# Attention and mixture-of-experts layer on one core: the value products of a step in one block instead of two, and four kinds of small operations at other places

## The chip, the cores and the metric

The kernel runs on one core of a Trainium2 chip. Times are device microseconds of one launch. PE is TensorE (matmuls), DVE is VectorE, ACT is ScalarE, POOL is GpSimd, SP is SyncE (here it only issues DMAs).

## What is computed

Four batches of 256 query rows attend to 512 context rows each, with 16 heads of 8 values; then a feed-forward part with eight experts of which two are used, and one shared one. Cut to what matters:

```python
q = layernorm(x).reshape(4, 256, 16, 8)                     # k and v are both ctx
energy = einsum('nqhd,nkhd->nhqk', q, ctx)                  # (4, 16, 256, 512)
energy = where(mask == 0, -1e20, energy)
attn = softmax(energy / sqrt(8), axis=3)
x = x + einsum('nhqk,nkhd->nqhd', attn, ctx).reshape(4, 256, 128) @ W_out.T + b_out
h = layernorm(x)
scores = softmax(h @ gate_w.T)                              # top 2 of 8 by scores + bias
x = x + sum_e mlp_e(h) * combine[:, e] + mlp_shared(h)
```

## The kernel before

Each engine has its own program, written out by hand; the order in which code stands is the order in which the engine works, and semaphores hold the engines together. Nothing is scheduled by a compiler.

The attention part is a loop over 16 steps n (four batches b = n // 4 times four groups of four heads, g = n % 4), and in each step over four tiles u. A tile is 128 context rows by 256 queries by 4 heads. For each tile TensorE does, in this order:

- `max_unit`, twice (L1163): the scores in the other orientation, queries in the partitions. VectorE reads each such unit (`row_max`, L859) and takes the maximum over the context rows. These units run seven tiles ahead (`LOOK`), so at tile 0 of step n TensorE issues the last unit pair of step n + 1.
- `scores` (L1204), in between, and `masked` (L1218), which adds the mask by a matmul with the identity. Then ScalarE takes the exponential (L528). TensorE may start on tile u + 2 only when the exponential of tile u is done, as `scores_free` waits for it ahead of the tile's units.

The maxima go through GpSimd (`shift_parts`, L695 to L701), which splits them in three bf16 parts, back to TensorE (operation "shift", L1113, four transposes), and ScalarE copies them into the stationary rows of the next step (L465). The next step's scores have their maximum taken off so.

The probabilities of step n - 1 are multiplied by the values during step n (`values`, L1233, fp32, into bank `PVB`). The function is called for the tiles that the table `VALUES_AT` gives: tiles 0 and 1 behind tile 0 of step n, tiles 2 and 3 behind tile 1. ScalarE copies the product (`pv_copy`, L472), TensorE turns it at tile 3 (`transpose_out`, L1242), and VectorE divides by the sums (`normalize`, L868 and L872).

Small operations stand at fixed places, given by `misc_ops(n, u, place)`; place "a" is ahead of the values at that tile, "b" behind them. They are "shift" and "turn" (the queries of the next batch), "oT" (the attention output turned), "wout" (output product; VectorE adds the residual, L878, and takes the statistics, L816 and L819, which GpSimd takes up in `deviation`, L614), "xT" (the normalised row turned, L1127), "gate" (the gate product, L1133, copied by VectorE, L883) and "cwT". The last four go with the batch before. ScalarE and VectorE follow the same table with the parts they do.

The units and the small operations share three PSUM banks in rotation (`RING`). `settle` notes for each operation what held its bank earlier, and `taken` makes TensorE wait until that has been read: an operation waits for the reader of the one three places ahead.

`HIGH_AT` gives the tiles behind which ScalarE casts one expert's weights (`w_high`, L501); GpSimd subtracts the cast part in the steps of `LOW_AT` (`w_low`, L726). After step 15 comes the feed-forward part (`h1`, `h3`, `down`, all L1248), with no place touched by the change.

Of the kernel before, what the change touches and what calls it, by code (L numbers as in the profile page):

```python
# [30 lines left out]
B, SQ, D, SK = 4, 256, 128, 512  # L31
# [4 lines left out]
KT = SK // P  # L36
# [74 lines left out]
def build(nc, x, ctxT, ctx, mask, maskT, wo, bo, gateT, gbias, ffn, cst, idb, outT, comb):  # L111
    with ExitStack() as st:
# [44 lines left out]
        oT = xhat[1][:].rearrange("p t d -> p (t d)")  # L157
# [112 lines left out]
        def misc_ops(n, u, place):  # L270
            b, g = divmod(n, GROUPS)
            at = (g, u, place)
            ops = []
            if (u, place) == (1 if n else 2, "b") and n + 1 < STEPS:
                ops.append(("shift", n + 1))
            if b + 1 < B:
                ops += {(1, 3, "b"): [("turn", 2 * b + 2)]}.get(at, [])
            if b:
                ops += {(1, 0, "b"): [("oT", b - 1)], (1, 1, "a"): [("wout", b - 1)], (2, 0, "b"): [("xT", b - 1)],
                        (2, 3, "a"): [("gate", b - 1)]}.get(at, [])  # L280
            if (n, u, place) == CWT0:
                ops.append(("cwT", 0))
            return ops
# [3 lines left out]
        CWT0 = (GROUPS * 3 + 3, 0, "b")  # L287
        MASKS_AT = [(1, 0), (3, 0), (7, 0)]
        TURNED_AT = [(2, 0), (6, 0), (10, 0)]
        VALUES_AT = {0: (0, 1), 1: (2, 3)}  # L290
        TURN_AT = 3
        HIGH_AT = [(2, 3), (4, 3), (6, 3), (8, 3), (10, 3), (12, 3)]
        LOW_AT = [3, 5, 7, 9, 11, 13]
        misc_all = [("turn", 0), ("turn", 1), ("shift", 0)]
        for n in range(STEPS):
# [138 lines left out]
        def _(act):  # L434
# [33 lines left out]
            def pv_copy(n):  # L468
                act.wait_ge(pv_ok, n + 1)
                if n:  # L470
                    act.wait_ge(pvt_ok, n)
                nc.scalar.copy(pv_sb[:], ps[:, PVB, 0:SQ]).then_inc(pv_copied, 1)  # L472
# [49 lines left out]
            for n in range(STEPS):  # L522
                for u in range(KT):
# [7 lines left out]
                    for op in misc_ops(n, u, "a"):  # L531
                        misc_use(*op)
                    if u == max(VALUES_AT) and n:
                        pv_copy(n - 1)
                    for op in misc_ops(n, u, "b"):
                        misc_use(*op)
                    if (n, u) == ROUTE0:
                        route_exp(0)
                    if (n, u) in HIGH_AT:
                        w_high(HIGH_AT.index((n, u)))  # L540

# [534 lines left out]
        def _(pe):  # L1076
# [223 lines left out]
            for n in range(STEPS):  # L1300
                for u in range(KT):
                    if (n, u) == (STEPS - 1, 0):
                        taken(holder[MAXB])
                        taken(holder[MAXB + 1])
                        h1(0)
                    if u == TURN_AT and n:
                        transpose_out(n - 1)
                    scores_free(n, u)
                    if (n, u) == (0, 0):
                        for c in range(CG):  # L1310
                            scores(n, u, c)
                        masked(n, u)
                    if n == 0 and u < TURN_AT:
                        fill(3)
                    own = units(n, u)
                    for c in range(CG):
                        if own:
                            max_unit(own[c])
                        if (n, u) != (0, 0):
                            scores(n, u, 1 - c)  # L1320
                    if (n, u) != (0, 0):
                        masked(n, u)
                    if (n, u) == (0, TURN_AT):
                        fill(3)
                    for op in misc_ops(n, u, "a"):
                        misc_op(*op)
                    if u in VALUES_AT and n:
                        values(n - 1, VALUES_AT[u])
                    for op in misc_ops(n, u, "b"):
                        misc_op(*op)  # L1330

# [101 lines left out]
```

## Time and profile before

| | |
|---|---|
| median of 3 runs | 213.38 us (213.32 to 213.52) |
| the profiled execution | 213.18 us |
| its span in the trace | 211.4 us |
| TensorE busy (granted clock 1.0 in all 40 slices) | 197.4 us, 93% |
| VectorE busy | 163.8 us, 77% |
| ScalarE busy | 143.3 us, 68% |
| GpSimd busy | 131.9 us, 62% |

The span is what the trace covers from the first to the last instruction; the 1.8 us between it and the execution's time lie around it. Busy shares are means over a start, the attention steps and the feed-forward part. In the trace every fp32 matmul stands as two records, so the 16 records of one value half are 8 matmuls.

### The profile page before, as it was taken

What the parts mean: (1) busy time and instruction counts of PE and PEld (TensorE: products, weight loads), DVE (VectorE), ACT (ScalarE), POOL (GpSimd) and SP (SyncE); (2) the same over time, 40 slices, a digit from 0 to 9 for tenths busy, and PEclk for the clock granted to TensorE, in tenths of its full rate; (3) what the DMA queues carried; (4) which work ended last, traced back from release to release, by engine and by line L of the source; (5) the groups of instructions that cost most, each with busy time, mean ns of one, the idle gap of its engine ahead of it and who ended that gap; (6) DMA issues with size and microseconds to landing.
All of it is one profiled execution on the core that took longest, in us unless ns stands there. A gap on an engine that the chain in (4) does not pass through costs nothing.

```text
span 211.4 us, 5559 instructions
## 1 busy us (share of the span) xinstructions
PE 197.4 (93%) x2142; PEld 125.1 (59%) x2142; DVE 163.8 (77%) x420; ACT 143.3 (68%) x178; POOL 131.9 (62%) x219
## 2 busy tenths in 40 slices
PE   1899899999999999999999999999899999999992
PEld 1564345454545545555555546788688888888871
DVE  5999988989898898987899600787976557758673
ACT  4773678978788878887888778466744554655541
POOL 6067897798898968937318500697606656477640
PEclk9999999999999999999999999999999999999999
DMA  6735999635058420240000005030004512321003
GB/s 171 255 97 94 279 316 232 179 88 177 3 70 247 111 78 3 53 126 6 0 3 3 0 18 196 18 92 7 2 14 140 176 51 78 120 70 58 0 0 99
DMA packets 18122, 19.70 MB, mean 93 GB/s; under 512 B 4720, under 2 KB 12720, under 8 KB 18096
## 3 DMA queue, kind: packets, MB, share of 16 engines
q1 hardware_dynamic: 17488, 18.95, 32.3%
q10 hardware_dynamic: 608, 0.39, 0.7%
q8 instruction: 17, 0.28, 0.5%
q14 instruction: 9, 0.07, 0.1%
HBM read 14.59 MB, written 0.56 MB: 72 GB/s over the span
## 4 chain that ended last, share of the span: by engine, by line
PE 52%; DVE 22%; POOL 14%; issue 5%; ACT 4%; DMA 2%; POOLq 0%; DVEq 0%; ACTq 0%
PE ps L1248 29%; DVE junk L859 12%; PE ps L1233 8%; PE ps L1163 5%; PE ps L1204 3%; PE ps L1218 3%; POOL xhat L626 2%; PE ps L1113 2%; POOL w_p L726 2%; DMA vN<-in_ctx 2%; POOL q_wide L695 1%; DVE g_p L1025 1%; POOL q_wide L663 1%; DVE prob L1020 1%; POOL q_wide L665 1%
## 5 line engine op out<-in xcount | busy, mean ns | idle before, releaser
L859 DVE CUSTOM_DVE_ANT_0 junk<-ps,mask_b 128x512 bf16<-128x512 f32 x128 | 81.5, 686 | 8.5 <-PE ps L1163 8.4
L528 ACT ACTIVATE prob<-ps 128x1024 f32<-128x1024 f32 x64 | 65.4, 1024 | 16.5 <-PE ps L1218 14.7
L791 POOL TENSOR_TENSOR prob<-prob 128x512 f32<-128x512 f32 x32 | 44.6, 1414 | 37.7 <-ACT prob L546 28.2
L1163 PE MATMUL ps<-k_st,q_st 51*64 51x512 bf16 x256 | 41.7, 392 | 2.3 <-DVE rmax L859 0.8
L1248 PE MATMUL ps<-xn_p,w_p 128*128 128x512 f32 x168 | 42.8, 398 | 0.0
L1204 PE MATMUL ps<-q_st,k_st 51*64 51x256 bf16 x512 | 41.1, 278 | 0.0
L1248 PEld LDWEIGHTS ps<-xn_p,w_p 128*128 128x128 f32 x168 | 30.8, 188 | 6.9 <-issue 0.4
L1233 PE MATMUL ps<-prob,v_st 128*32 128x256 f32 x512 | 34.1, 385 | 0.2 <-ACT prob L528 0.2
L546 ACT ACTIVATE prob<-ps 128x1024 f32<-128x1024 f32 x17 | 17.5, 1029 | 16.7 <-PE ps L1248 12.4
L1163 PEld LDWEIGHTS ps<-k_st,q_st 51*64 51x64 bf16 x256 | 13.6, 104 | 20.3 <-issue 10.6
L1218 PE MATMUL ps<-mask_t,identb 64*64 64x512 bf16 x128 | 24.7, 378 | 0.0
L1218 PE MATMUL ps<-mask_s,identb 64*64 64x512 bf16 x128 | 24.7, 377 | 0.0
L1233 PEld LDWEIGHTS ps<-prob,v_st 128*32 128x32 f32 x512 | 13.4, 109 | 15.0 <-issue 7.7
L1204 PEld LDWEIGHTS ps<-q_st,k_st 51*64 51x64 bf16 x512 | 16.0, 105 | 1.7 <-issue 1.3
L695 POOL CAST q_wide<-rmax 128x8 bf16<-128x8 f32 x16 | 5.7, 354 | 18.0 <-DVE rmax L859 18.0
L1020 DVE TENSOR_TENSOR ps<-prob,ps 128x1024 f32<-128x1024 f32 x11 | 13.5, 1227 | 2.9 <-POOL prob L791 2.5
L1273 PE MATMUL ps<-identb 128*128 128x256 bf16 x48 | 8.8, 323 | 4.5 <-DMA identb<-in_idb 4.5
L1218 PEld LDWEIGHTS ps<-mask_s,identb 64*64 64x64 bf16 x128 | 12.5, 106 | 0.0
L1218 PEld LDWEIGHTS ps<-mask_t,identb 64*64 64x64 bf16 x128 | 12.2, 106 | 0.0
L1248 PE MATMUL ps<-xn_p,k_st 128*128 128x512 f32 x48 | 12.1, 395 | 0.0
L1248 PE MATMUL ps<-k_st,w_p 128*128 128x512 f32 x42 | 11.1, 400 | 0.8 <-DVE k_st L1025 0.8
L465 ACT COPY q_st<-ps 128x512 bf16<-128x512 bf16 x16 | 9.4, 585 | 3.7 <-PE ps L1113 3.5
(139 smaller groups left out, 327.0 us busy)
## 6 DMA issues: line engine op xcount, KB each, us to landing
prob<-comb_dram SPq DMA_DIRECT2D x16, 256.0 KB, 3.2
w_raw<-in_ffn SPq DMA_DIRECT2D x9, 384.0 KB, 3.3
k_st<-k_part SPq DMA_DIRECT2D x36, 64.0 KB
mask_i<-in_mask SPq DMA_DIRECT2D x4, 512.0 KB, 5.4
mask_ti<-in_maskT SPq DMA_DIRECT2D x4, 512.0 KB, 6.1
mask_s<-mask_t SPq DMA_DIRECT2D x8, 128.0 KB, 2.9
vN<-in_ctx SPq DMA_DIRECT2D x1, 768.0 KB, 8.5
kT<-in_ctxT SPq DMA_DIRECT2D x1, 512.0 KB, 8.7
```

Source lines behind the costliest of these rows:

```text
L465: nc.scalar.copy(q_st[b][:, 2 * g:2 * g + 2, :].rearrange("p r q -> p (r q)"), ps[:, home["shift", n], 0:SQ].bitcast(BF16)).then_inc(shift ...
L528: nc.scalar.activation(prob[n % 2][:, u].rearrange("p j q -> p (j q)"), ps[:, bank:bank + 2, :].rearrange("p a q -> p (a q)"), ACT.Exp, sc ...
L546: nc.scalar.activation(sil[v % 2], ps[:, H1(v):H1(v) + MT, :].rearrange("p m t -> p (m t)"), ACT.Silu).then_inc(sil_ok, 1)
L791: G.tensor_tensor(own, own, cb[k % 3], ALU.mult).then_inc(scaled_ok, 1)
L859: V.tensor_tensor_reduce(out=junk[:, (CG * tile + c) % 3, :], in0=ps[:, max_bank(n, w, c), :], in1=mask_b[:, QT * b + t, :], scale=1.0, sc ...
L1020: V.tensor_tensor(product(v), sil[v % 2], ps[:, bank:bank + MT, :].rearrange("p m t -> p (m t)"), ALU.mult).then_inc(gat_ok, 1)
L1163: ins = T.matmul(ps[half:half + RG, max_bank(n, w, c), :], rows(q_st, b, c)[:, 2 * g + i, P * t + half:P * t + half + RG], rows(k_st, b, c ...
L1204: T.matmul(ps[half:half + RG, 2 * (u % 2) + c, SQ * i:SQ * (i + 1)], rows(k_st, b, c)[:, 2 * g + i, P * u + half:P * u + half + RG], rows( ...
L1218: ins = T.matmul(ps[half:half + RG, 2 * (u % 2) + c, :].rearrange("p (i q) -> p i q", i=2), identb[RG * c:RG * (c + 1), 0, RG * c:RG * (c ...
L1233: ins = T.matmul(ps[32 * j:32 * j + 32, PVB, 0:SQ], v_st[:, n % GROUPS, u, j, :], prob[n % 2][:, u, j, :], start=(u == 0), stop=(u == KT - 1),
L1248: ins = T.matmul(ps[:, bank, :], lhs[a], rhs[b], start=start and k == 0, stop=stop and k == 2, skip_group_check=True)
L1273: T.matmul(ps[:, PVB, 0:2 * P], identb[:, 0, :], identb[:].rearrange("p a b -> p (a b)"), start=True, stop=True)
```

## The change

Two tables and the places in `misc_ops` are changed, and one call is split.

- `VALUES_AT`: the value products of all four tiles of step n - 1 stand behind tile 0 of step n. They are issued by two calls, so that only the last tile's waits for the last exponential. ScalarE's `pv_copy` stands behind exponential 0 instead of exponential 1, as its place is `max(VALUES_AT)`.
- The shift keeps its place behind tile 1; the values that stood between that tile's masks and the shift are gone (in steps 5, 9 and 13 "wout" still stands there).
- "xT" moves from behind tile 0 to behind tile 2 of the group-2 steps (6, 10, 14). "gate" moves from tile 3 of those steps to behind tile 0 of the next step (7 and 11), behind the values; for step 14 it stays.
- `HIGH_AT`: the six casts of ScalarE move from tile 3 to tile 0 of the same steps.

```diff
@@ misc_ops
             if b:
-                ops += {(1, 0, "b"): [("oT", b - 1)], (1, 1, "a"): [("wout", b - 1)], (2, 0, "b"): [("xT", b - 1)],
-                        (2, 3, "a"): [("gate", b - 1)]}.get(at, [])
+                ops += {(1, 0, "b"): [("oT", b - 1)], (1, 1, "a"): [("wout", b - 1)], (2, 2, "b"): [("xT", b - 1)],
+                        ((3, 0, "b") if b < B - 1 else (2, 3, "a")): [("gate", b - 1)]}.get(at, [])
@@ tables
-        VALUES_AT = {0: (0, 1), 1: (2, 3)}
+        VALUES_AT = {0: range(KT)}
         TURN_AT = 3
-        HIGH_AT = [(2, 3), (4, 3), (6, 3), (8, 3), (10, 3), (12, 3)]
+        HIGH_AT = [(2, 0), (4, 0), (6, 0), (8, 0), (10, 0), (12, 0)]
@@ TensorE's loop
                     if u in VALUES_AT and n:
-                        values(n - 1, VALUES_AT[u])
+                        values(n - 1, VALUES_AT[u][:-1])
+                        values(n - 1, VALUES_AT[u][-1:])
```

TensorE's order in step 1, from the masks of tile 0 to the shift, before (L1163 are the units, L1204 the scores, L1218 the masks, L1233 the values, L1113 the shift):

```order
L1218 MATMUL ps<-mask_t,identb 64x512
L1233 MATMUL ps<-prob,v_st 32x256 x8
L1163 MATMUL ps<-k_st,q_st 64x512 x2
L1204 MATMUL ps<-q_st,k_st 64x256 x4
L1163 MATMUL ps<-k_st,q_st 64x512 x2
L1204 MATMUL ps<-q_st,k_st 64x256 x4
L1218 MATMUL ps<-mask_t,identb 64x512
L1218 MATMUL ps<-mask_s,identb 64x512 x2
L1218 MATMUL ps<-mask_t,identb 64x512
L1233 MATMUL ps<-prob,v_st 32x256 x8
L1113 MATMUL ps<-identb,q_wide 128x128 x4
```

and in the changed kernel:

```order
L1218 MATMUL ps<-mask_t,identb 64x512
L1233 MATMUL ps<-prob,v_st 32x256 x16
L1163 MATMUL ps<-k_st,q_st 64x512 x2
L1204 MATMUL ps<-q_st,k_st 64x256 x4
L1163 MATMUL ps<-k_st,q_st 64x512 x2
L1204 MATMUL ps<-q_st,k_st 64x256 x4
L1218 MATMUL ps<-mask_t,identb 64x512
L1218 MATMUL ps<-mask_s,identb 64x512 x2
L1218 MATMUL ps<-mask_t,identb 64x512
L1113 MATMUL ps<-identb,q_wide 128x128 x4
```

The second half of the values has moved up, ahead of tile 1, and nothing stands between that tile's masks and the shift.

TensorE's order from the end of tile 3 of step 6 into step 7, before, with the gate product at L1133:

```order
L1133 MATMUL ps<-gate_sb,xn 128x8 x2
L1163 MATMUL ps<-k_st,q_st 64x512 x2
L1204 MATMUL ps<-q_st,k_st 64x256 x4
L1163 MATMUL ps<-k_st,q_st 64x512 x2
L1204 MATMUL ps<-q_st,k_st 64x256 x4
L1218 MATMUL ps<-mask_t,identb 64x512
L1218 MATMUL ps<-mask_s,identb 64x512 x2
L1218 MATMUL ps<-mask_t,identb 64x512
L1233 MATMUL ps<-prob,v_st 32x256 x8
```

and in the changed kernel:

```order
L1218 MATMUL ps<-mask_s,identb 64x512 x2
L1218 MATMUL ps<-mask_t,identb 64x512
L1233 MATMUL ps<-prob,v_st 32x256 x16
L1133 MATMUL ps<-gate_sb,xn 128x8 x2
L1163 MATMUL ps<-k_st,q_st 64x512 x2
L1204 MATMUL ps<-q_st,k_st 64x256 x4
```

The gate product has moved behind the values of step 7, ahead of tile 1; the transposes of xT (L1127) stood ahead of tile 1 of step 6 and stand behind its tile 2 now.

ScalarE's order in step 2, from exponential 0, before (L528 exponentials, L472 the copy of the products, L465 the shift's copy, L501 the weight cast):

```order
L528 ACTIVATE prob<-ps 128x1024 x2
L472 COPY pv_sb<-ps 128x256
L465 COPY q_st<-ps 128x512
L528 ACTIVATE prob<-ps 128x1024 x2
L501 CAST w_p_0<-w_raw 128x768
```

and in the changed kernel:

```order
L528 ACTIVATE prob<-ps 128x1024
L472 COPY pv_sb<-ps 128x256
L501 CAST w_p_0<-w_raw 128x768
L528 ACTIVATE prob<-ps 128x1024
L465 COPY q_st<-ps 128x512
```

The copy of the products has moved ahead of the exponential of tile 1, and the cast stands behind it; the shift's copy has stayed behind that exponential.

## Rows read from the trace of the kernel before

The times in the timelines are microseconds from the span's start.

**Rows 1.** The page: busy time of each engine over the span.

```profile
PE 197.4 (93%) x2142; PEld 125.1 (59%) x2142; DVE 163.8 (77%) x420; ACT 143.3 (68%) x178; POOL 131.9 (62%) x219
```

**Rows 2.** Busy time by step: window, length, engines (instructions), clock, DMA share, GB/s.

```profile
33.27:39.36 6.09, 6.06 (x106) 3.08 (x103) 5.40 (x18) 5.17 (x8) 4.69 (x13) 1.00 0.98 186
39.36:45.97 6.61, 6.11 (x106) 3.09 (x103) 5.92 (x20) 5.66 (x8) 5.72 (x10) 1.00 0.49 122
...
52.18:67.45 15.27, 14.68 (x228) 8.00 (x224) 13.90 (x46) 12.77 (x18) 13.75 (x30) 1.00 0.44 103
...
101.12:107.33 6.21, 6.11 (x106) 3.09 (x102) 5.62 (x21) 5.04 (x9) 1.37 (x7) 1.00 0.01 3
107.33:121.98 14.65, 14.56 (x211) 7.75 (x207) 11.88 (x42) 11.27 (x16) 8.24 (x16) 1.00 0.00 1
```

**Rows 3.** Timeline of TensorE in steps 12 and 13: start, duration, line, tiles.

```profile
104.04 0.38 PE L1113 MATMUL ps<-identb,q_wide 128*128 128x128 bf16 x4
104.35 0.40 PE L1163 MATMUL ps<-k_st,q_st 51*64 51x512 bf16 x2
...
105.13 0.44 PE L1242 MATMUL ps<-cs,pv_sb 128*128 128x128 f32 x2
105.50 0.40 PE L1163 MATMUL ps<-k_st,q_st 51*64 51x512 bf16 x2
...
106.37 0.40 PE L1163 MATMUL ps<-k_st,q_st 51*64 51x512 bf16 x2
...
106.77 0.40 PE L1163 MATMUL ps<-k_st,q_st 51*64 51x512 bf16 x2
...
108.70 0.40 PE L1163 MATMUL ps<-k_st,q_st 51*64 51x512 bf16 x2
```

**Rows 4.** Timeline of VectorE in steps 12 and 13; in brackets idle time before.

```profile
102.64 0.18 DVE L913 TENSOR_REDUCE r<-lg 128x4 f32<-128x32 f32 x1
...
104.80 0.69 DVE L859 CUSTOM_DVE_ANT_0 junk<-ps,mask_b 128x512 bf16<-128x512 f32 x1 [0.52 <-PE ps L1163]
...
106.64 0.20 DVE L868 RECIPROCAL rsum<-ps 128x8 f32<-128x8 f32 x1
...
107.02 0.68 DVE L859 CUSTOM_DVE_ANT_0 junk<-ps,mask_b 128x512 bf16<-128x512 f32 x1
...
109.26 0.69 DVE L859 CUSTOM_DVE_ANT_0 junk<-ps,mask_b 128x512 bf16<-128x512 f32 x1 [0.33 <-PE ps L1163]
...
110.49 0.42 DVE L878 TENSOR_TENSOR xs<-ps,xs 128x256 f32<-128x256 f32 x1
...
111.46 0.25 DVE L819 BATCH_NORM_AGGREGATE mv<-stat 128x2 f32<-128x6 f32 x2
```

**Rows 5.** Timeline of ScalarE: steps 2 and 3, then step 12.

```profile
39.34 0.83 ACT L501 CAST w_p<-w_raw 128x768 fp32r<-128x768 f32 x1
40.06 1.02 ACT L528 ACTIVATE prob<-ps 128x1024 f32<-128x1024 f32 x1
...
105.25 2.17 ACT L528 ACTIVATE prob<-ps 128x1024 f32<-128x1024 f32 x2 [0.20 <-PE ps L1218]
```

**Rows 6.** Timeline of GpSimd: taking up the statistics in steps 5 and 13.

```profile
57.37 0.24 POOL L614 TENSOR_SCALAR vareps<-mv 128x2 f32<-128x2 f32 x1
...
111.80 0.23 POOL L614 TENSOR_SCALAR vareps<-mv 128x2 f32<-128x2 f32 x1 [1.71 <-DVE mv L819]
```

**Rows 7.** Chain that ended last, steps 13 to 15: start, duration, what.

```profile
109.61 0.64 PE ps L1123 x4
...
119.45 0.54 PE ps L1133 x4
...
122.05 1.00 PE ps L1233 x16
...
125.46 1.03 ACT prob L528
...
126.53 1.93 PE ps L1233 x32
```

## The prediction

> **What bounds the kernel now.** I read the busy table first: over the whole span TensorE is at 93%, VectorE at 77% [rows 1]. That is an average, so I cut the attention part into steps. I let a "step" run from the moment its first tile ends (the value products start there) to the same moment of the next step. A step without extra operations lasts 6.09 us (33.27:39.36; two more windows, of steps 7 and 11, read the same) or 6.21 us (steps 4, 8 and 12), and TensorE is counted busy nearly throughout [rows 2]. But that count hides short waits, so I walked through step 12 in the timelines.
>
> Call the eight row-maximum units that TensorE issues in a step a, b (tile 0), c, d (tile 1), e, f (tile 2), g, h (tile 3). They rotate, with the small operations, through three PSUM banks. So a unit can be issued only when whatever stood three places ahead of it has been read: e waits for c, f for d (the shift transposes stand between d and e), the next a for f, the next b for g. In step 12, with 101.12 as zero, TensorE does the first half of the values, tile 1, the second half, then the shift transposes at 104.04 and e at 104.35; that tile ends at 105.13 (0.78), the transposes of the values take 0.37, g is at 105.50. Then the next a comes only at 106.37 and b at 106.77, though the tile before ended at 106.28 [rows 3]. Two things cause that. The exponential of tile 2 starts 0.12 after the tile's end (105.25) and a follows 1.12 behind that start [rows 3, 5]. And b waits for g: VectorE ends g at 106.64 and b is issued 0.13 later [rows 3, 4]. So the step is held by TensorE's own work and, at its end, by the exponential of tile 2 and by VectorE's place in the ring. VectorE takes 0.61 per unit and 0.38 for the normalising pair (106.64 to 107.02); it ends b 1.52 after tile 0 (102.64), and it idles 0.52 before e [rows 4]. It sees a unit 0.45 after its issue (104.35 to 104.80), 0.56 when an fp32 matmul stood ahead of it (108.70 to 109.26) [rows 3, 4].
>
> **The change, on a step without extras.** Zero is the end of tile 0. The values now take 1.93 in one run, by the row of the last step, instead of two runs of 1.00 [rows 7], so c is issued at 1.93 and not at 1.00. VectorE ends b at 1.52 as before, sees c at 2.49, ends it at 3.10 and d at 3.71. Tile 1 ends at 2.71, the shift transposes at 3.02 (0.31), and e goes out. f could follow 0.24 later, at 3.26, but d is read only at 3.71, so f goes at 3.84: 0.58 lost. In the kernel before, VectorE had read d before e was even issued; it idled then. The 0.07 saved by the longer run goes against it. Tile 2 ends at 4.39 (f + 0.55), its exponential starts at 4.51, the next a is at 5.63; g at 4.76, seen 5.32, ended 5.93, so b at 6.06, and tile 0 ends at 6.61. That repeats itself, since VectorE then ends b at 8.14, again 1.53 behind. So 6.61 for 6.09 or 6.21: **+0.5 in step 2, +0.4 each in steps 4, 8 and 12**.
>
> ScalarE: the copy of the products moves between exponentials 0 and 1, into time in which it waited; the shift copy now follows exponential 1, which starts at 2.83. Copy at about 3.85, end 4.43, and exponential 2 could start at about 4.35 against 4.51 needed: covered by 0.16 only. In the six even steps the weight cast comes there too; it takes 0.72 of ScalarE (39.34 to 40.06) [rows 5] and would let exponential 1 start at 3.09 for 2.83, so exponential 2 at 4.6: about +0.05, which I count as nothing. The cast's data lay ready: both first loads stand early in SyncE's queue, in step 1, and the first cast moves from 39.34 to about 35.6 (33.27 + 2.37). No DMA changes its place, and SyncE's and GpSimd's orders are unchanged.
>
> **Step 3** is 6.61 already, since the shift waited for GpSimd (VectorE had a mask operation in it) [rows 2]. The same chain leads to the shift at about 3.3 after the change, so f finds d read: **0**. Step 1 ends on GpSimd's chain for the next batch's queries: **0**.
>
> **Steps 5 and 6** (15.27 together [rows 2]; steps 9 and 10 repeat them). Their length is GpSimd's: its chain starts when b of step 5 is done and ends in the shift transposes of step 6. The residual comes later, because the output product stands behind the longer block: values 1.93, turn of o 0.37, tile 1, product 0.64 [rows 7], so it is written at 3.72; VectorE reads d until 4.08 and takes 1.22 for residual and statistics (110.49 to 111.71 [rows 4]): 5.3. GpSimd took them up at 57.37, which is 5.19 [rows 6]. So a tie, +0.1. Behind the shift xT (0.37) is added and gate (0.54 [rows 7]) taken away, in a stretch that VectorE holds: -0.1. **0** for both pairs.
>
> **Steps 7 and 11** now have the gate product behind the block: c only at 2.47, seen 3.03. In step 7 VectorE has, in its order, the copy of the gate's result and behind that the 0.61 of the next mask, so it reads c from 3.31: d ends at 4.53, f at 4.66, tile 2 at 5.21, g ends at 6.75, tile 0 at 7.43. In step 11 there is no mask: d 4.25, f 4.38, g 6.47, tile 0 at 7.15. Against 6.09: **+1.3 and +1.05**.
>
> **Steps 13 and 14** (14.65 [rows 2]). Here GpSimd waited 1.71 for the statistics, taken up at 111.80, 4.47 into step 13 [rows 6], and from there its chain leads to the last shift. They now come at 5.3: +0.83. Behind that shift stand now xT (0.37), and the gate must wait for the copy of xT, which must wait for exponential 2: gate at 2.4 where it was at 1.83 behind the shift: +0.55. **+1.4**. **Step 15**: exponential 1 starts at about 2.8 (values 1.93, then a small transpose and a tile without unit work, an estimate from the tile's 0.78), exponential 2 one exponential later, at 3.85; in the trace it started at 125.46, which is 3.48 [rows 7]: **+0.35**.
>
> The sum: 0.5 + 3 x 0.4 + 1.3 + 1.05 + 1.4 + 0.35 = 5.8. The feed-forward part behind it is moved as a whole. The profiled execution took 213.18 us (span 211.4); with 5.8 that is 219.0. The median shown, 213.38, is 0.2 above it, so **219.2**, less a little for those ties in which I took the later end: **219.0**.
>
> Unknown sizes, from both sides: the block's end is modelled, so c may be seen 0.45 and not 0.56 behind issue (-0.1 in seven steps, -0.7 in all); the gate behind the block costs at least its own 0.54 and at most 0.54 + 0.61 + 0.2 (-1.2 to +0.1 for two steps); the tail of 13 and 14 costs 0.83 to 1.6. ScalarE's cover of 0.16, if gone, costs up to 0.3 in six steps (+1.8). Together 216.3 to 221.
>
> **The rivals.** (1) Small version: the waits that I add fall on waits that were there, VectorE's place behind f costing 0.2 instead of 0.5. Then 4 x 0.2 + 2 x 0.54 + 0.83 + 0.2 = 2.9: 216.3. For it: VectorE idled 0.52 in each such step, so it has room; against: it idles at one place and is late at the other. (2) Faster: TensorE is the bound, and the ring deep enough. Then a step costs its work alone: 0.78 + 1.93 + 0.78 + 0.31 + 0.78 + 0.37 + 0.78 = 5.73, which is 0.36 less in steps 2, 7 and 11, 0.48 less in 4, 8 and 12, less two gates of 0.54 that move in: -1.4 in all, 211.8 (212.0 as median). It decides where d is read before TensorE is back at f, that is if VectorE ends d by 3.15 instead of 3.71, and if g is read by 5.2. The clock was 1.00 in every stretch [rows 2], so no clock can be won. The Trainium skill, Perfetto Trace Analysis, section Matmul Optimizations, wants matmuls back to back in batches; by that rule alone the change gains, and in this trace that would be 14 x 0.07 = 1.0 (212.2), and the trace has the clock at its full 2.4 GHz level already. (3) Heavier: ScalarE becomes the bound, since the shift copy behind exponential 1 delays exponential 2 in every step, +0.3 to +0.5 more in each of eight: 221.5 to 223. (4) The added waits and the savings cancel: 213.4.
>
> **How the numbers follow.** Forecast 0.60 (its own range 217.3 to 221), small version 0.20, faster 0.10, cancelled 0.04, heavier 0.06. 0.2% is about what a measurement of this kernel can tell from no change, so faster 0.11, same 0.04, slower 0.85. The range 214.5 to 221.0 takes in the forecast and most of the small version, and leaves out the faster and the heavier case.
>
> **What would show it.** In the changed profile a plain step should read 6.6; VectorE idles twice a step, up to 0.9 before c; TensorE waits for VectorE's maximum at f, inside tile 2, half a microsecond; GpSimd's wait for the statistics in step 13 grows from 1.7 to 2.5; steps 7 and 11 are above 7. I am wrong if tile 2 runs in 0.78 as before, if the wait before c is shorter than 0.6, or if steps 7 and 11 grow by less than the gate's 0.54.

## The result, and the profile after

The changed kernel takes 218.3 us (218.1 to 218.6, four runs) against 213.45 us (213.32 to 214.41, four runs) of the kernel before on the same chip: 1.022 times as long, interval 1.019 to 1.025. It is slower by 2.2%. The span of the profiled execution grew from 211.4 to 216.6 us, by 5.2, with the granted clock at full in both.

The page's busy times, which answer to [rows 1]:

```profile
PE 197.1 (91%) x2142; PEld 126.2 (58%) x2142; DVE 165.0 (76%) x420; ACT 142.0 (66%) x178; POOL 130.6 (60%) x219
```

No engine has more work than before. The same instructions (x2142, x420, x178, x219) take the same time within 1.3 us, and 5.2 us of idle time are added. The chip did not do more; it waited more.

The windows by step, cut at the starts of the value block as in [rows 2] (window, length, then each engine's busy time, the clock, DMA share, GB/s): steps 2, 3, 5 and 6, 7, 12, and 13 and 14.

```profile
33.42:39.92 6.50, 6.14 (x106) 3.16 (x103) 5.46 (x18) 5.76 (x8) 5.05 (x13) 1.00 1.05 178
39.92:46.52 6.60, 5.97 (x106) 3.17 (x102) 6.01 (x20) 5.04 (x7) 5.28 (x10) 1.00 0.53 115
53.00:68.18 15.18, 13.98 (x224) 7.53 (x221) 13.02 (x43) 11.88 (x17) 13.29 (x29) 1.00 0.36 96
68.18:75.45 7.27, 6.65 (x110) 3.67 (x107) 6.17 (x21) 4.91 (x7) 5.82 (x11) 1.00 0.41 110
104.12:110.64 6.52, 6.18 (x106) 3.18 (x102) 5.76 (x21) 5.56 (x9) 1.21 (x6) 1.00 0.01 3
110.64:126.83 16.19, 14.39 (x211) 7.94 (x207) 11.60 (x42) 10.74 (x15) 8.00 (x16) 1.00 0.01 1
```

Against [rows 2]: step 2 is 6.50 for 6.09, step 3 is 6.60 for 6.61, step 12 is 6.52 for 6.21, steps 5 and 6 together are 15.18 for 15.27, steps 13 and 14 are 16.19 for 14.65. Steps 7 and 11 are 7.27 and 7.02 for 6.09. Step 15, up to the last values, is 4.76 for 4.55.

TensorE in step 12 (start, duration, line, tiles, and in brackets the idle time before with what ended it), the part that [rows 3] shows of before:

```profile
104.12 1.93 PE L1233 MATMUL ps<-prob,v_st 128*32 128x256 f32 x32
105.98 0.40 PE L1163 MATMUL ps<-k_st,q_st 51*64 51x512 bf16 x2
...
107.03 0.38 PE L1113 MATMUL ps<-identb,q_wide 128*128 128x128 bf16 x4 [0.20 <-POOL q_wide L701]
107.38 0.40 PE L1163 MATMUL ps<-k_st,q_st 51*64 51x512 bf16 x2
...
107.90 0.40 PE L1163 MATMUL ps<-k_st,q_st 51*64 51x512 bf16 x2
...
108.89 0.40 PE L1163 MATMUL ps<-k_st,q_st 51*64 51x512 bf16 x2
...
110.08 0.40 PE L1163 MATMUL ps<-k_st,q_st 51*64 51x512 bf16 x2
```

VectorE in the same step; [rows 4] has before:

```profile
106.54 0.69 DVE L859 CUSTOM_DVE_ANT_0 junk<-ps,mask_b 128x512 bf16<-128x512 f32 x1 [0.50 <-PE ps L1163]
107.15 0.08 DVE L859 DVE_READ_ACCUMULATOR2_ANT rmax<- 128x1 f32 x1
...
107.76 0.08 DVE L859 DVE_READ_ACCUMULATOR2_ANT rmax<- 128x1 f32 x1
...
109.33 0.69 DVE L859 CUSTOM_DVE_ANT_0 junk<-ps,mask_b 128x512 bf16<-128x512 f32 x1 [0.19 <-PE ps L1163]
109.94 0.08 DVE L859 DVE_READ_ACCUMULATOR2_ANT rmax<- 128x1 f32 x1
```

Unit c is seen at 106.54 and read at 107.15. Unit e goes out at 107.38, 0.23 behind that. Unit d is read at 107.76, and f goes out at 107.90, 0.14 behind that, which is 3.78 from the step's start. Without its wait f would have followed e by 0.24, as the walk of the prediction has it, so the wait at f is 0.28.

The shift waits 0.20 for GpSimd here and stands at 2.91 from the step's start, where it stood before (104.04, or 2.92). But GpSimd is not what sets e. In steps 2, 4, 8 and 12 e stands at 3.26 to 3.29, each time 0.23 behind the end of c. In step 12 the two come almost together (e stands 0.35 behind the shift, and stood 0.31 behind it before), but in step 2 the shift was there at 2.70, with no wait for GpSimd, and e waited for c's maximum:

```profile
36.71 0.40 PE L1163 MATMUL ps<-k_st,q_st 51*64 51x512 bf16 x2 [0.21 <-DVE rmax L859]
```

So both units of tile 2 wait for VectorE, and from e to its end the tile takes 1.08 where it took 0.78 (from 104.35 to 105.13). Unit g is then at 108.89 (4.77 from the step's start; before it was 105.50, or 4.38), and VectorE ends it at 109.94, so b is issued at 110.08.

ScalarE in the same step, which answers to the last row of [rows 5]:

```profile
106.12 0.37 ACT L472 COPY pv_sb<-ps 128x256 f32<-128x256 f32 x1 [0.85 <-PE ps L1233]
...
106.52 0.82 ACT L501 CAST k_st<-w_raw 128x768 fp32r<-128x768 f32 x1
107.24 1.02 ACT L528 ACTIVATE prob<-ps 128x1024 f32<-128x1024 f32 x1
108.16 0.59 ACT L465 COPY q_st<-ps 128x512 bf16<-128x512 bf16 x1
108.62 3.17 ACT L528 ACTIVATE prob<-ps 128x1024 f32<-128x1024 f32 x3
```

It waits 0.85 for the end of the value block, and then works without a gap up to the next step: exponential 1, shift copy, exponentials 2, 3 and 0. The shift copy ends at 108.75, and g, which takes the bank of the shift, goes 0.14 later. So ScalarE stands right beside the ring here; in step 2 there is more room, as the copy has ended at 37.93 and g goes at 38.16. The Trainium skill (ScalarE: Activation LUTs, section What ACT_TABLE_LOAD costs) gives an activation whose scale and bias are constants 186 ns and 0.833 ns a column, which for the 1024 columns of an exponential is an estimate of 1.04 us; the trace agrees with 1.02 for one.

GpSimd, for the second row of [rows 6]:

```profile
115.98 0.24 POOL L614 TENSOR_SCALAR vareps<-mv 128x2 f32<-128x2 f32 x1 [2.57 <-DVE mv L819]
```

Its wait for the statistics in step 13 is 2.57 for 1.71. They are taken up 5.34 into the step, where it was 4.47. What this moves stands on TensorE in step 14, with [rows 7] for before:

```profile
121.82 0.38 PE L1113 MATMUL ps<-identb,q_wide 128*128 128x128 bf16 x4 [1.01 <-POOL q_wide L701]
...
124.26 0.58 PE L1133 MATMUL ps<-gate_sb,xn 128*128 128x8 f32 x4 [0.15 <-ACT xn L491]
```

The last shift waits 1.01 us, and the gate comes 2.44 behind it, at its wait for the copy of xT.

### The profile page after: what moved, and what is told of

Its sections match the earlier page's. It is cut to its first block, busy times and chain, and to the rows that moved or that the text cites. A ratio compares the mean times of both kernels' runs of the same rounds, so it can differ in the third digit from the quotient of the medians.

```text
span 216.6 us, 5559 instructions
## 1 busy us (share of the span) xinstructions
PE 197.1 (91%) x2142; PEld 126.2 (58%) x2142; DVE 165.0 (76%) x420; ACT 142.0 (66%) x178; POOL 130.6 (60%) x219
## 4 chain that ended last, share of the span: by engine, by line
PE 55%; DVE 24%; ACT 7%; issue 6%; POOL 5%; DMA 2%; DVEq 0%; POOLq 0%; ACTq 0%
PE ps L1248 28%; DVE junk L859 13%; PE ps L1233 10%; PE ps L1163 6%; PE ps L1218 3%; PE ps L1204 3%; ACT prob L528 2%; PE ps L1242 2%; DMA vN<-in_ctx 2%; DVE g_p L1025 1%; DVE prob L1020 1%; DVE k_st L1025 1%; DVE stat L816 1%; POOL k_st L726 1%; DVE rmax L859 1%
## 5 line engine op out<-in xcount | busy, mean ns | idle before, releaser
L528 ACT ACTIVATE prob<-ps 128x1024 f32<-128x1024 f32 x64 | 65.1, 1026 | 15.0 <-PE ps L1218 14.0
L791 POOL TENSOR_TENSOR prob<-prob 128x512 f32<-128x512 f32 x32 | 43.5, 1381 | 37.5 <-ACT prob L546 27.8
L1163 PE MATMUL ps<-k_st,q_st 51*64 51x512 bf16 x256 | 42.9, 393 | 5.1 <-DVE rmax L859 1.7
L1204 PE MATMUL ps<-q_st,k_st 51*64 51x256 bf16 x512 | 42.5, 279 | 0.3 <-ACT prob L528 0.3
L1248 PE MATMUL ps<-xn_p,w_p 128*128 128x512 f32 x168 | 42.8, 398 | 0.0
L1248 PEld LDWEIGHTS ps<-xn_p,w_p 128*128 128x128 f32 x168 | 30.8, 188 | 6.9 <-issue 0.4
L1233 PE MATMUL ps<-prob,v_st 128*32 128x256 f32 x512 | 30.9, 382 | 0.3 <-ACT prob L528 0.3
L1163 PEld LDWEIGHTS ps<-k_st,q_st 51*64 51x64 bf16 x256 | 13.8, 104 | 25.9 <-issue 13.0
L1218 PE MATMUL ps<-mask_s,identb 64*64 64x512 bf16 x128 | 24.8, 378 | 0.0
L1218 PE MATMUL ps<-mask_t,identb 64*64 64x512 bf16 x128 | 24.7, 377 | 0.0
L1233 PEld LDWEIGHTS ps<-prob,v_st 128*32 128x32 f32 x512 | 15.0, 109 | 13.5 <-issue 4.0
L695 POOL CAST q_wide<-rmax 128x8 bf16<-128x8 f32 x16 | 5.2, 328 | 21.1 <-DVE rmax L859 21.1
L1204 PEld LDWEIGHTS ps<-q_st,k_st 51*64 51x64 bf16 x512 | 16.2, 105 | 2.0 <-issue 1.2
L472 ACT COPY pv_sb<-ps 128x256 f32<-128x256 f32 x16 | 6.0, 372 | 12.5 <-PE ps L1233 12.5
L1218 PEld LDWEIGHTS ps<-mask_s,identb 64*64 64x64 bf16 x128 | 12.5, 106 | 0.0
L1218 PEld LDWEIGHTS ps<-mask_t,identb 64*64 64x64 bf16 x128 | 12.3, 106 | 0.1
L1248 PE MATMUL ps<-xn_p,k_st 128*128 128x512 f32 x48 | 12.1, 395 | 0.0
L1248 PE MATMUL ps<-k_st,w_p 128*128 128x512 f32 x42 | 11.2, 403 | 0.8 <-DVE k_st L1025 0.8
```

The lines of the kernel that those rows point to most:

```text
L528: nc.scalar.activation(prob[n % 2][:, u].rearrange("p j q -> p (j q)"), ps[:, bank:bank + 2, :].rearrange("p a q -> p (a q)"), ACT.Exp, sc ...
L791: G.tensor_tensor(own, own, cb[k % 3], ALU.mult).then_inc(scaled_ok, 1)
L1163: ins = T.matmul(ps[half:half + RG, max_bank(n, w, c), :], rows(q_st, b, c)[:, 2 * g + i, P * t + half:P * t + half + RG], rows(k_st, b, c ...
L1204: T.matmul(ps[half:half + RG, 2 * (u % 2) + c, SQ * i:SQ * (i + 1)], rows(k_st, b, c)[:, 2 * g + i, P * u + half:P * u + half + RG], rows( ...
L1218: ins = T.matmul(ps[half:half + RG, 2 * (u % 2) + c, :].rearrange("p (i q) -> p i q", i=2), identb[RG * c:RG * (c + 1), 0, RG * c:RG * (c ...
L1233: ins = T.matmul(ps[32 * j:32 * j + 32, PVB, 0:SQ], v_st[:, n % GROUPS, u, j, :], prob[n % 2][:, u, j, :], start=(u == 0), stop=(u == KT - 1),
```

## Experiments

All lengths below are from value block to value block. Four profiled executions lost 0.9 to 1.2 us ahead of step 1 to TensorE's clock (last section), so the kernels are compared by the distance from step 1's value block to the last one and by single steps, beside their median. In the table, "steps 1 to 12" ends where step 13's values start. The ratio of an experiment goes by the kernel before as it was measured beside it, with a median of 213.30, 214.08 or 213.27 us.

| kernel | median us (range) | ratio, interval | steps 1 to 12 | to the last block |
|---|---|---|---|---|
| before | 213.45 (213.32 to 214.41) | | 81.08 | 100.28 |
| changed | 218.3 (218.1 to 218.6) | 1.022, 1.019 to 1.025 | 84.31 | 105.26 |
| before, block alone | 217.38 (217.19 to 218.27) | 1.020, 1.017 to 1.022 | 84.09 | 104.43 |
| all but the block | 214.29 (214.11 to 215.12) | 1.005, 1.003 to 1.007 | 81.42 | 101.20 |
| changed, gate back | 218.29 (217.97 to 219.26) | 1.024, 1.021 to 1.027 | 84.20 | 105.13 |
| changed, casts back | 217.81 to 218.94, and 366.8 once | 1.024, 1.020 to 1.027 | 83.88 | 104.82 |
| changed, xT back | 217.78 (217.69 to 218.66) | 1.021, 1.018 to 1.024 | 84.24 | 104.59 |
| changed, subtraction earlier | 218.39 (217.69 to 218.68) | 1.022, 1.019 to 1.025 | 84.30 | 104.78 |
| before, half maxima | 207.74 (207.53 to 207.98) | 0.973, 0.971 to 0.975 | 77.50 | 96.67 |
| changed, half maxima | 213.69 to 213.88 at full clock, else 216.33 to 217.78 | 1.005, 1.000 to 1.009 | 81.86 | clock fell |
| changed, shift behind tile 2 | 217.4 at full clock, 220.5 at 0.98 | 1.027, 1.019 to 1.035 | 83.08 | 104.35 |
| before, shift behind tile 2 | 211.21 (211.08 to 211.46) | 0.990, 0.989 to 0.992 | 78.68 | 98.22 |
| the same and subtractions moved | 211.22 (211.08 to 211.43) | 0.990, 0.988 to 0.992 | 78.73 | 98.17 |
| changed, half maxima and shift behind tile 2 | 214.48 to 215.93, clock at most 0.99 | 1.009, 1.005 to 1.012 | 81.16 | clock fell |

**The block alone.** The kernel before with the one-block order and its two calls, and nothing else.

```diff
-        VALUES_AT = {0: (0, 1), 1: (2, 3)}
+        VALUES_AT = {0: range(KT)}
-                        values(n - 1, VALUES_AT[u])
+                        values(n - 1, VALUES_AT[u][:-1])
+                        values(n - 1, VALUES_AT[u][-1:])
```

> The kernel before with the values of a step in one block and nothing else moved. Ring theory (the block makes VectorE see unit c 0.9 us later, f waits for d): +0.3 to +0.5 us in each of steps 2, 4, 7, 8, 11, 12, +0.9 in 13 and 14, +0.2 in 15: 3.0 to 3.8 us above the kernel before, some 216.8. Rival (the small operations carry the loss, the block is free or pays 0.07 per step): within 0.5 us of the kernel before or below it.

Measured 217.38, 3.9 above before, and 4.15 more between the blocks. The windows of steps 2, 5 and 6:

```profile
33.49:39.99 6.50, 6.14 (x106) 3.15 (x102) 5.46 (x18) 5.13 (x7) 5.00 (x13) 1.00 0.97 172
...
53.07:61.34 8.27, 7.74 (x120) 4.25 (x116) 6.97 (x26) 6.74 (x10) 6.78 (x17) 1.00 0.12 20
61.34:68.83 7.49, 7.10 (x112) 3.85 (x108) 6.62 (x21) 5.87 (x9) 7.02 (x13) 1.00 0.65 189
```

Step 2 is 6.50 as in the changed kernel, and step 12 is 6.48 for its 6.52. So the block makes the loss of a plain step by itself, and four fifths of the whole. It also adds 0.49 to each of the pairs 5 and 6, and 9 and 10. The expected 3.0 to 3.8 had left that out, and the changed kernel doesn't show it.

**All but the block.** The changed kernel with the values in two halves.

```diff
-        VALUES_AT = {0: range(KT)}
+        VALUES_AT = {0: (0, 1), 1: (2, 3)}
```

> The changed kernel with the values back in two halves: xT, gate and the casts stay moved. Ring theory: the gate costs its own 0.54 in steps 7 and 11 and gives back about 0.3 in 6 and 10, xT behind the last shift costs 0.5: +0.5 to +1.3 us over the kernel before, 213.9 to 214.7. Rival (small operations carry the loss): +3 us or more.

Measured 214.29, and 0.92 more between the blocks than before. With the block's 4.15 that is 5.07, where the changed kernel has 4.98: the parts add up. Steps 6 and 7 (the window before them is step 6):

```profile
60.05:67.07 7.02, 6.25 (x108) 3.24 (x105) 6.28 (x18) 5.78 (x9) 6.57 (x14) 1.00 0.65 183
67.07:73.70 6.63, 6.60 (x110) 3.60 (x107) 6.09 (x21) 5.18 (x7) 5.47 (x11) 1.00 0.48 119
```

Step 6 was 7.49 and step 7 was 6.09: the gate takes 0.47 out of one and puts 0.54 into the other, and the same in steps 10 and 11. The rest is step 14 with 0.58 and step 12 with 0.26 (6.47 for 6.21): there the cast at tile 0 stands behind a small exponential (L486), and exponential 1 starts at 2.81 from the step's start, where it started at 2.09. The result lies in the expected range.

**The gate back.** The changed kernel with the gate at tile 3 of steps 6 and 10.

```diff
-                        ((3, 0, "b") if b < B - 1 else (2, 3, "a")): [("gate", b - 1)]}.get(at, [])
+                        (2, 3, "a"): [("gate", b - 1)]}.get(at, [])
```

> The changed kernel with the gate product back at tile 3 of steps 6 and 10. Ring theory: steps 7 and 11 fall from 7.27 and 7.02 to 6.5, steps 6 and 10 grow by 0.2 to 0.4 each: 0.7 to 1.2 us below the changed kernel. Rival (the gate costs only its 0.54 wherever it stands): no difference.

The median stands at 218.29, where it was, and 0.13 less lies between the blocks. Steps 6 and 7:

```profile
62.47:69.99 7.52, 6.80 (x112) 3.77 (x109) 6.65 (x21) 5.97 (x9) 7.04 (x13) 1.00 0.67 189
69.99:76.47 6.48, 6.16 (x107) 3.17 (x103) 5.55 (x18) 4.79 (x6) 5.05 (x10) 1.00 0.57 103
```

Step 7 falls from 7.27 to 6.48, so the gate does cost 0.79 there. Step 6 rises from 6.91 to 7.52, which is the gate's own 0.61 again. I had expected a small rise, as I took that stretch to be held by VectorE; it is TensorE's own time, and the gate is paid for once wherever it stands. The rival was right.

**The casts back.** The changed kernel with ScalarE's casts at tile 3.

```diff
-        HIGH_AT = [(2, 0), (4, 0), (6, 0), (8, 0), (10, 0), (12, 0)]
+        HIGH_AT = [(2, 3), (4, 3), (6, 3), (8, 3), (10, 3), (12, 3)]
```

> The changed kernel with ScalarE's six weight casts back at tile 3. Ring theory: in steps 2, 4, 8 and 12 the shift copy ends 0.3 earlier, so g is issued 0.05 to 0.1 earlier: 0 to 0.5 us below the changed kernel. Rival (ScalarE is the bound in the changed kernel's even steps): the four steps fall from 6.5 to 6.2 and the kernel by 1.2 us or more.

Of four executions one took 366.8 us, for a reason that nothing here shows; the others took 217.81 to 218.94. Steps 2 and 6:

```profile
34.47:40.97 6.50, 6.14 (x106) 3.15 (x102) 5.46 (x18) 5.14 (x7) 4.99 (x13) 1.00 1.37 134
62.33:69.05 6.72, 6.18 (x108) 3.28 (x105) 6.04 (x18) 4.98 (x8) 6.27 (x13) 1.00 0.65 196
```

Step 2 doesn't move with 0.62 less work on ScalarE in it (5.14 for 5.76 in the changed kernel), so here the cast is free, as VectorE is later than ScalarE in that step. Steps 6 and 10 give back 0.19 each, and 0.44 less lies between the blocks, as expected.

**Half of VectorE's maximum.** Both kernels with the row maximum taken over the first 256 of a unit's 512 columns; half of the columns are left out of the maximum.

```diff
-                    V.tensor_tensor_reduce(out=junk[:, (CG * tile + c) % 3, :], in0=ps[:, max_bank(n, w, c), :], in1=mask_b[:, QT * b + t, :],
+                    V.tensor_tensor_reduce(out=junk[:, (CG * tile + c) % 3, 0:SK // 2], in0=ps[:, max_bank(n, w, c), 0:SK // 2], in1=mask_b[:, QT * b + t, 0:SK // 2],
```

> The kernel before with each row maximum taken over the first 256 of 512 context columns only (the shift is then a smaller bound, the softmax otherwise the same). VectorE's unit falls from 0.61 to about 0.35 us. Ring theory: VectorE's small waits in the kernel before go (0.2 to 0.3 in each plain step), GpSimd's stay: 210.5 to 212.5.

> The changed kernel with the same half maximum. Ring theory: unit d is read by 3.2 us behind tile 0, so f is no longer held, tile 2 runs in 0.78, and plain steps fall from 6.5 to 6.1-6.25, where ScalarE's chain of exponential 1, shift copy and exponential 2 takes over; steps 7 and 11 fall by 0.6 or more. Distance to the half-maximum kernel before: 2 to 3 us in place of 5. Rival (ScalarE's order alone holds the step, VectorE is a bystander): the distance stays 4.5 to 5.

Both missed. The kernel before gains 5.7 us, more than expected, 1.8 of it ahead of step 1; its plain steps become 5.91. The changed kernel gains only 4.5 (213.8), and its distance to the other one grows to 6.1 us instead of falling to 2 or 3. If VectorE's lateness in the ring were the whole cause, it had to shrink. TensorE in step 12 of the changed kernel with half maxima, at unit g:

```profile
104.74 0.40 PE L1163 MATMUL ps<-k_st,q_st 51*64 51x512 bf16 x2 [0.51 <-ACT q_st L465]
```

and ScalarE there:

```profile
102.38 0.82 ACT L501 CAST k_st<-w_raw 128x768 fp32r<-128x768 f32 x1
103.10 1.03 ACT L528 ACTIVATE prob<-ps 128x1024 f32<-128x1024 f32 x1
104.01 0.59 ACT L465 COPY q_st<-ps 128x512 bf16<-128x512 bf16 x1
```

f no longer waits. Now g waits, for ScalarE's shift copy, which stands behind exponential 1, which stands behind the weight cast and the block. A second holder was hidden beside the first. Steps 2 and 3 of that kernel:

```profile
32.19:38.50 6.31, 5.90 (x107) 3.24 (x103) 3.80 (x20) 5.66 (x8) 5.60 (x13) 1.00 1.33 172
38.50:44.56 6.06, 5.87 (x106) 3.24 (x102) 3.96 (x20) 4.74 (x7) 5.35 (x10) 1.00 0.68 150
```

Step 2 has a cast at tile 0, and so have steps 4, 8 and 12; they fall only to 6.31 (step 12 to 6.42), where the kernel before needs 5.91. Step 3 has none, its exponential 1 starts at 2.76 from the step's start and not at 3.00, and it is 6.06, where the kernel before needs 5.95. So of the 0.40 that are left in step 2 some 0.25 to 0.3 go with the cast that the change moved ahead of exponential 1 (an estimate from these two steps); the cast was free as long as VectorE held the step. The rival doesn't hold either, since the changed kernel did gain from VectorE's relief.

**xT back.** The changed kernel with xT behind tile 0 of the group-2 steps.

```diff
-                ops += {(1, 0, "b"): [("oT", b - 1)], (1, 1, "a"): [("wout", b - 1)], (2, 2, "b"): [("xT", b - 1)],
+                ops += {(1, 0, "b"): [("oT", b - 1)], (1, 1, "a"): [("wout", b - 1)], (2, 0, "b"): [("xT", b - 1)],
```

> The changed kernel with xT back behind the values at tile 0 of steps 6, 10 and 14. There it lies in front of a shift for which TensorE waits for GpSimd (1.01 us in step 14). Theory: step 14 loses xT's 0.3 and the gate's wait of 0.15, steps 6 and 10 about 0.2 each: 0.6 to 1.0 below the changed kernel. Rival (xT costs its time at either place): no difference.

Step 14 is 7.93 for 8.53, as expected; steps 6 and 10 give only 0.04 each (6.87 for 6.91), where 0.2 was expected. The gate of step 14 waited for xT's copy, and 0.60 of that step's loss is this order.

**The last subtraction earlier.** The changed kernel with GpSimd's last weight subtraction in step 12 instead of 13, out of the chain that leads to the last shift.

```diff
-        LOW_AT = [3, 5, 7, 9, 11, 13]
+        LOW_AT = [3, 5, 7, 9, 11, 12]
```

> The changed kernel with GpSimd's last weight subtraction (1.83 us) in step 12 instead of 13, behind which GpSimd stood idle 5.1 us. Theory (steps 13 and 14 are GpSimd's chain from the late statistics to the last shift, and that subtraction is part of the chain): the wait of 1.01 at the last shift goes, 0.8 to 1.0 us below the changed kernel. Rival (the tail of step 14 is ScalarE's and TensorE's): no difference.

TensorE at the last shift of that kernel:

```profile
122.32 0.38 PE L1113 MATMUL ps<-identb,q_wide 128*128 128x128 bf16 x4 [0.55 <-POOL q_wide L701]
```

Step 14 is 8.06 for 8.53, half of what I expected. The wait falls from 1.01 to 0.55 and no further, though GpSimd has 1.83 us less to do: the shift's first operation on GpSimd now waits 1.26 us for VectorE's maximum.

**The shift behind tile 2.** The next two take the shift out of the place between d and e, where its operands are late and its copy stands ahead of exponential 2; one in each kernel.

```diff
-            if (u, place) == (1 if n else 2, "b") and n + 1 < STEPS:
+            if (u, place) == (2, "b") and n + 1 < STEPS:
```

> The changed kernel with the next step's shift multiplications issued behind the third tile's scores in every step (in step 0 they stand there already) instead of behind the second's. They no longer stand between units d and e; ScalarE's shift copy comes behind its second exponential, and GpSimd has one tile more of time for the shift's operands. Theory (the first exponential, the shift copy and the second exponential are a chain of ScalarE that holds the changed step nearly as long as the ring of banks does): taking one link out of that chain shortens the plain steps 2, 4, 8 and 12 from 6.5 to 6.2 to 6.4 us, and steps 3, 6 and 10, whose shift waits for GpSimd, by up to 0.5 us each; 1.5 to 3 us in all, 215.3 to 216.8 us. Rival (only the ring and VectorE hold the step): e merely waits for VectorE where the shift stood before, the plain steps stay at 6.5 us and only the GpSimd waits go, 0 to 1 us in all, 217.3 to 218.3 us.

> The kernel before with the next step's shift behind the third tile in every step. Its plain steps (6.09 to 6.21 us) are held by units c, e and g waiting for VectorE, and ScalarE is done early, so both theories leave them within 0.1 us. Step 3 (6.61 us), and the pairs 5+6 and 9+10 (15.27 us each), wait for the shift's operands from GpSimd: theory says that one tile more of time takes 0.3 to 0.5 us off each, 1 to 1.5 us in all, 212.0 to 212.5 us. Rival (the time comes back at f, which then waits for c's maximum, and for the exponential of the next step's tile 0, whose shift copy is later): no difference, 213.0 to 214.0 us.

In the changed kernel the plain steps fall to 6.33 to 6.46 and step 3 from 6.60 to 6.29, but the pair 5 and 6 stays (15.26 for 15.18), and step 14 grows by 0.25: 0.9 in all, between the two expectations. Its step 4, and ScalarE's shift copy and the next a in it:

```profile
45.82:52.16 6.34, 5.91 (x107) 3.18 (x103) 6.08 (x23) 5.42 (x8) 5.61 (x12) 1.00 0.51 160
...
50.64 0.60 ACT L465 COPY q_st<-ps 128x512 bf16<-128x512 bf16 x1
...
51.38 0.40 PE L1163 MATMUL ps<-k_st,q_st 51*64 51x512 bf16 x2
```

VectorE is busy 6.08 of 6.34, which looks like the bound. But a stands 0.14 behind the end of ScalarE's copy, and the last experiment, in which VectorE has a third less to do, leaves this step at 6.34.

In the kernel before the move is a gain, 2.1 us or 1.0%, and this kernel beats both. Steps 3, 5 and 6, and 13 and 14 of it:

```profile
39.60:45.70 6.10, 5.93 (x107) 3.04 (x103) 6.01 (x20) 5.57 (x8) 5.43 (x10) 1.00 0.62 133
51.79:66.36 14.57, 14.37 (x228) 7.90 (x224) 13.83 (x46) 12.30 (x18) 13.17 (x29) 1.00 0.44 100
105.31:120.29 14.98, 14.27 (x210) 7.72 (x206) 11.95 (x42) 11.16 (x16) 8.21 (x16) 1.00 0.00 1
```

Step 3 gains 0.51, the pairs 0.70 and 0.71, and steps 4, 8 and 12 about 0.12 each. Steps 13 and 14 lose 0.33 of it, since ScalarE's shift copy now comes behind an exponential and the gate waits for it. The gain beyond the expected 1 to 1.5 us is in the pairs and in those three steps.

**The same with the subtractions moved.** The kernel just shown, with the last cast at tile 0 of step 12 and the subtractions in steps 10, 11 and 12.

```diff
-        HIGH_AT = [(2, 3), (4, 3), (6, 3), (8, 3), (10, 3), (12, 3)]
-        LOW_AT = [3, 5, 7, 9, 11, 13]
+        HIGH_AT = [(2, 3), (4, 3), (6, 3), (8, 3), (10, 3), (12, 0)]
+        LOW_AT = [3, 5, 7, 10, 11, 12]
```

> The kernel before with the shift behind the third tile, and beside it two entries of the lists of weight work changed: the last rounding at tile 0 of step 12 instead of tile 3, and the last three subtractions of GpSimd in steps 10, 11 and 12 instead of 9, 11 and 13. Theory: in step 9 the subtraction stood in the chain that ends at step 10's shift, so 0.3 to 0.9 us go beside what the shift's new place takes off; 211.2 to 212.2 us. Rival (the pair 9+10 is held by its weight and projection matmuls, not by GpSimd): the same as the kernel with only the shift moved, within 0.3 us.

Nothing: 211.22, and the pair 9 and 10 is 14.56 in both. With the shift later, GpSimd's subtraction is no longer what that pair waits for. The rival's number was right; what does hold the pair was not looked at.

**Both holders taken from the changed kernel.** Half maxima (half of the columns left out) and the shift behind tile 2.

> The changed kernel with the shift behind the third tile and with the maximum of a unit taken over the first 256 of its 512 columns (this leaves half the columns out of the maximum). With the half maximum alone the changed kernel's plain steps were 6.31 us and 213.8 us in undisturbed runs, the kernel before with it 5.90 us and 207.7 us. Theory (VectorE with the ring, and ScalarE's chain of exponential, shift copy, exponential, each hold the changed step): with both taken away the plain steps fall to 5.9 to 6.05 us and the time to 209 to 211 us. Rival (the distance of about 6 us to the kernel before has another cause, such as the value block itself): 212.5 to 213.8 us.

The theory fell, for the steps and for the time; the time is above the rival's range too, since TensorE's clock fell in all four executions. Steps 3 and 4:

```profile
38.37:44.47 6.10, 5.64 (x106) 3.23 (x103) 3.97 (x20) 4.74 (x7) 5.52 (x10) 1.00 0.76 169
44.47:50.81 6.34, 5.70 (x107) 3.23 (x103) 4.01 (x23) 5.37 (x8) 5.66 (x15) 1.00 0.92 177
```

Steps 2, 4 and 8 are 6.34 and step 12 is 6.46. With full maxima and the same place of the shift they were 6.33, 6.34, 6.34 and 6.46: VectorE's relief changes nothing in them. Step 3, which has no cast, is 6.10 for 6.29, so there VectorE still had a part. The kernel before with half maxima needs 5.91 in a plain step and 5.95 in step 3. TensorE in step 3, where the next a stands:

```profile
43.69 0.40 PE L1163 MATMUL ps<-k_st,q_st 51*64 51x512 bf16 x2 [0.46 <-ACT q_st L465]
```

and ScalarE in that step:

```profile
40.37 0.37 ACT L472 COPY pv_sb<-ps 128x256 f32<-128x256 f32 x1 [0.86 <-PE ps L1233]
41.13 1.94 ACT L528 ACTIVATE prob<-ps 128x1024 f32<-128x1024 f32 x2 [0.39 <-PE ps L1218]
42.96 0.59 ACT L465 COPY q_st<-ps 128x512 bf16<-128x512 bf16 x1
```

ScalarE idles 0.86 and 0.39 us under the block and under tile 1. From there exponential 1, exponential 2 and the copy run without a gap, and the next step's first unit waits for the copy. I had taken one link out of the chain only to have the chain end at another place. Both orders of the shift leave ScalarE's work behind a start that the block has put 0.86 us later (c is issued 1.86 from the step's start, and was at 1.00), and in the even steps behind the cast as well. The two kernels with half maxima and the casts back at tile 3 were not run.

## Why the prediction was right, point by point

The forecast of 219.0 against 218.3 came from its own mechanism, but the zero for two pairs of steps came out by luck, one unit stood too early in the walk, two of its signs did not come, and one engine was underrated.

- **A plain step** (+0.5, +0.4): measured +0.41 in step 2, +0.27 and +0.31 in steps 4 and 12. The walk is in the trace: c seen at 2.42 (walk 2.49), d read at 3.64 (3.71), f at 3.78 (3.84), g at 4.77 (4.76), tile 0's end at 6.52 (6.61). The first 0.07 is the block: I took c to go out at 1.93, by the length of the record, and it went at 1.86. The 0.1 at the end is where I let VectorE see g 0.56 behind its issue, and it was 0.44.
- **Steps 7 and 11** (+1.3, +1.05): +1.18 and +0.93, off by the same 0.1. With the gate back step 7 is 0.79 and step 11 is 0.54 shorter, as the walk had it (0.82, 0.54).
- **Steps 3 and 1** (0): 0 and +0.07.
- **Steps 5 and 6** (0 for both pairs): −0.09, but not because GpSimd holds the pair and the gate's place is free. The block alone made the pair 0.49 longer, and the gate's removal took 0.6 out of step 6. "A stretch that VectorE holds: −0.1" was the failing sentence; the two errors cancelled, which was luck. The shift of step 6 came only 0.16 later from the start of step 5 (11.53 for 11.37), so up to there the chain of GpSimd did absorb the block; behind it nothing did.
- **Steps 13 and 14** (+1.4): +1.54. GpSimd's wait is 2.57 (2.5 forecast), the gate stands 2.44 behind the shift (2.4), and xT's part is 0.60 (0.55).
- **Step 15** (+0.35): +0.21.
- **ScalarE** as a rival (+0.3 to +0.5 more in each step): it didn't come on top. But the cover of 0.16 was gone in step 12, where it works without a gap from 106.12 on and g goes 0.14 behind its copy. The half maxima showed that it would hold a step with a cast at 6.31 by itself, and a step without one at 6.06.
- **The signs.** A plain step (6.5), steps 7 and 11, GpSimd's wait and tile 2 (1.08 for 0.78) came as listed, within 0.1. Two did not. The wait at f is 0.28 and not half a microsecond. And VectorE's wait before c was to be at least 0.6: it is 0.86 in step 2 but 0.50 in step 12, where two small operations of VectorE fill part of the 0.91 between the end of b and c. By that sign as it stands step 12 spoke against the forecast.

The walk let e go at 3.02, right behind the shift, and f at 3.26 if nothing held it. By its own list of who waits for whom, e waits for c, which it had read at 3.10, so e could not go at 3.02: this was the step that it missed. Measured, e goes at 3.26, 0.23 behind c, and f at 3.78, behind d. So VectorE's lateness costs 0.24 at e and 0.28 at f, 0.52 together for the 0.58 that the walk had put on f alone; the sum survived because d, the later of the two, was in it. The small version fails there: it had 0.2. The faster one fails where it said it would, since d is read at 3.64 and not by 3.15.

The rule of the Trainium skill (Perfetto Trace Analysis, section Matmul Optimizations), matmuls back to back in batches, asks for this block. The trace agrees that the run saves TensorE something: what follows the block starts 1.86 behind its start, where two halves took 1.00 each, so 0.14 a step, where the prediction had read 0.07 from the 1.93 and 1.00 of [rows 7]. It disagrees on the outcome: TensorE's busy share fell from 93% to 91%, and the clock had been full already.

What the experiments add: the loss isn't a property of the ring alone. The longer block starts tile 1 0.86 us later, and VectorE (c) and ScalarE (exponential 1) both start from tile 1. In the changed kernel VectorE is the later of the two. With VectorE relieved ScalarE holds the step, and 0.40 is left where a cast stands ahead of exponential 1, 0.11 where none does. With the shift moved as well, ScalarE's chain still holds it, at 6.34 and 6.10. That it does is shown by what TensorE waits for, and by the steps that don't change with VectorE's work; a version with ScalarE's own work cut was not tried.

## What to carry to other kernels

Work that only TensorE needs, put in one long run, starves every engine that lives on TensorE's other output; split it so that each of them has a tile in hand while the run lasts, and judge the run by what the readers do in it, not by its own length. When you take one holder away, look which instruction starts right behind the bound: with one at 6.50 and the next at 6.31, halving the first's work gives only the distance to the second. A small operation that costs nothing in such a place (the cast) can be what holds the step once the first holder is gone. An operation that waits for a slow side chain belongs as late as its reader allows: the shift one tile later gave the kernel before 1.0%.

## What the runs showed of the hardware

TensorE's clock fell in some executions of the same kernel and not in others. The changed kernel with the gate back, windows from 6 to 14 us (the granted clock is the third number from the end):

```profile
6.00:10.00 4.00, 3.23 (x28) 2.20 (x25) 3.82 (x13) 2.72 (x6) 0.00 (x0) 1.00 0.87 288
10.00:12.00 2.00, 1.23 (x15) 0.90 (x12) 1.84 (x5) 0.58 (x1) 0.89 (x2) 0.79 0.02 6
12.00:14.00 2.00, 2.00 (x17) 1.13 (x15) 1.78 (x7) 1.16 (x2) 1.86 (x3) 0.50 0.65 149
```

The clock was at half, the 1.2 GHz level, for over two microseconds, and step 1 began 1.2 us later; TensorE had been busy 3.23 of 4.00 us and 1.23 of 2.00 us in the windows up to there. In the kernel before it was 3.67 and 1.39, and with the block alone 3.42 and 1.23, both with the clock at 1.00. What sets the one case apart from the other is open. In the profiled execution of the changed kernel with half maxima the last shift waited 1.59 us, and within three microseconds of it the clock was here:

```profile
120.00:124.00 4.00, 4.00 (x22) 2.89 (x22) 0.17 (x1) 0.99 (x1) 1.49 (x3) 0.50 0.00 0
```

Six fp32 records of the product that stands there (L1248) took 2.91 us instead of 1.64, and the execution took 216.75 us where those at full clock took 213.8. The fall came behind that wait, and cost more than the wait's own length; that the wait caused it was not tested by itself.
